# The first K and V weight tiles are asked for without waiting for the first chunk of x

### What is the reference?

```python
x = x + _L0_attn_ref(_layernorm(x, axis=-1), Wr, Wk, Wv, Wo, decay, ln_w)
x = x + _L0_ffn_ref(_layernorm(x, axis=-1), W, b, lora_down, lora_up, down_aux, up_aux)

# attention part, x is (4, 4096, 1024), all weights 1024 x 1024
r = jax.nn.sigmoid(jnp.einsum('btd,ed->bte', x, Wr))
k = jnp.einsum('btd,ed->bte', x, Wk)
v = jnp.einsum('btd,ed->bte', x, Wv)
...
kv = k * v
cum = jnp.cumsum(kv / jnp.clip(scale, 1e-10)[None], axis=1)
state = cum * scale[None]
y = _rmsnorm(r * state, ln_w)
return jnp.einsum('btd,ed->bte', y, Wo)
```

### What does the change do?

One wait goes from GpSimd's program. GpSimd issues the loads of K0 and V0 as its first two instructions of the program, where it waited for chunk 0 to land before them. All else, the next weight loads after `rsqrt_first(0)` and `rsqrt_first(1)` too, stays where it is.

```diff
                 e.dma_start(out=dst[:, m * 1024:(m + 1) * 1024], in_=src[m]
                             ).then_inc(s[m], 16)
 
-            e.wait_ge(d_x[0], 16)
             weights(WK, Wk_h, 0, d_wk)
             weights(WV, Wv_h, 0, d_wv)
             rsqrt_first(0)
```

### What does the profiler show before the change?

How to read it: one execution, slowest core, us unless ns; L and a number is a source line. 1 busy time by engine, 2 the same in 40 slices (tenths; PEclk the granted TensorE clock), 3 DMA queues, 4 the chain that set the end, 5 groups by cost and what they waited for, 6 DMA issues and landing times.

```text
span 447.3 us, 7310 instructions; the slowest of 8 cores (446.0 to 447.3 us)
## 1 busy us (share of the span) xinstructions
PE 434.5 (97%) x2314; PEld 208.5 (47%) x2314; DVE 296.0 (66%) x483; ACT 167.3 (37%) x182; POOL 212.4 (47%) x242
## 2 busy tenths in 40 slices
PE   8899999999999999998999999999999999999996
PEld 3464444445444444444445545455454444444443
DVE  1739564465555789996786766867756556664676
ACT  1885554454443522113523515325152142122330
POOL 1664101166666325564746754566663553655210
PEclk9999999999999999999999999999999999999999
DMA  7989952657785812213114133211214112112014
GB/s 203 238 185 176 225 137 53 158 140 171 184 167 163 261 70 96 91 52 93 49 48 140 33 111 96 94 48 49 94 48 141 47 49 94 46 52 71 29 43 188
DMA packets 15957, 49.58 MB, mean 111 GB/s; under 512 B 2202, under 2 KB 2202, under 8 KB 15920
## 3 DMA queue, kind: packets, MB, share of 16 engines
q1 hardware_dynamic: 9072, 31.51, 21.9%
q0 software_dynamic: 6272, 15.52, 17.3%
q10 hardware_dynamic: 576, 2.10, 1.6%
HBM read 47.32 MB, written 8.39 MB: 125 GB/s over the span
## 4 chain that ended last, share of the span: by engine, by line
PE 86%; DMA 5%; DVE 4%; issue 2%; POOL 1%; ACT 1%; SPq 0%; DVEq 0%; POOLq 0%; ACTq 0%
PE PS L359 55%; PE PS L493 12%; PE PS L513 12%; PE PS L327 3%; DMA XT<-x_pre 2%; DMA XR<-x_pre 2%; PE PS L343 2%; ACT lnc L795 1%; PE PS L351 1%; PE PS L474 1%; DVE bn L593 1%; PE PS L457 1%; DVE bn L594 1%; POOL SQ L947 0%; DVE yT L672 0%
## 5 line engine op out<-in xcount | busy, mean ns | idle before, releaser
L359 PE MATMUL PS<-lnT,WV 128*128 128x512 bf16 x496 | 115.0, 379 | 0.6 <-DVE KP L743 0.6
L359 PE MATMUL PS<-lnT,WK 128*128 128x512 bf16 x496 | 115.1, 379 | 0.0
L829 ACT ACTIVATE TH<-PS 128x512 f32<-128x512 f32 x32 | 19.1, 596 | 166.4 <-PE PS L359 166.4
L359 PEld LDWEIGHTS PS<-lnT,WK 128*128 128x128 bf16 x496 | 47.7, 98 | 59.8 <-issue 4.3
L359 PEld LDWEIGHTS PS<-lnT,WV 128*128 128x128 bf16 x496 | 47.9, 98 | 56.0 <-issue 1.1
L359 PE MATMUL PS<-lnT,WR 128*128 128x512 bf16 x256 | 60.5, 379 | 0.0
L493 PE MATMUL PS<-WO,yT 128*128 128x512 bf16 x256 | 57.8, 379 | 0.0
L513 PE MATMUL PS<-WF,ln2T 128*128 128x512 bf16 x256 | 57.7, 379 | 0.0
L924 POOL TENSOR_TENSOR rs<-ve,kconst 128x1 f32<-128x1 f32 x32 | 17.8, 558 | 68.7 <-DVE ve L598 68.7
L795 ACT ACTIVATE lnc<-XT,nb,rs 128x1024 bf16<-128x1024 f32 x27 | 33.4, 1238 | 43.7 <-POOL nb L927 43.7
L750 DVE TENSOR_TENSOR_SCAN STA<-dec,carry,KP 128x512 f32<-128x512 f32 x32 | 45.1, 1411 | 5.5 <-DVE KP L743 5.5
(11 more groups left out here) (101 smaller groups left out, 486.6 us busy)
## 6 DMA issues: line engine op xcount, KB each, us to landing
XT<-x_own SPq DMA_DIRECT2D x18, 512.0 KB, 5.2
XR<-x_own SPq DMA_DIRECT2D x14, 512.0 KB, 3.8
out<-X SPq DMA_DIRECT2D x14, 512.0 KB, 2.7
XT<-x_pre SPq DMA_DIRECT2D x10, 512.0 KB, 8.4
X<-WfT POOLq DMA_DIRECT2D x8, 512.0 KB, 4.1
WK<-WkT POOLq DMA_DIRECT2D x8, 256.0 KB, 12.0
WV<-WvT POOLq DMA_DIRECT2D x8, 256.0 KB, 12.9
WR<-WrT POOLq DMA_DIRECT2D x8, 256.0 KB, 5.6
```

The source lines that it names most:

```text
L359: ins = e.matmul(psum, W[:, m * 1024 + kc * 128: m * 1024 + (kc + 1) * 128], lnT[:, o:o + 512], start=(kc == 0), stop=(kc == 7))
L829: e.activation(out=TH[i % 2][:], in_=bank(0), func=AF.Tanh, scale=0.5).then_inc(a_th, 1)
```

### How long did it take before?

| what | us |
|---|---|
| time, median of 3 runs | 449.69 (449.19 to 452.32) |
| time of the profiled execution | 448.84 |
| span of its slowest core (6) | 447.3 |
| spans of the 8 cores | 446.0 to 447.3 |
| TensorE (matmuls) busy | 434.5 (97%) |
| VectorE busy | 296.0 (66%) |
| GpSimd busy | 212.4 (47%) |
| ScalarE busy | 167.3 (37%) |

### What was predicted before the run?

The prediction took full DMA engines and a busy ScalarE to bound the first 30 us. A start about 2 us later minus 1.1 us won back gave about 0.9 us; 449.7 + 0.9 = 450.6 us, range 448.7 to 453.2.

### Did it help?

New time over old: 1.0057, so slower.

The changed kernel takes 452.96 us (452.73 to 453.17), against 449.69 us (449.15 to 452.32) for the kernel before it in the same comparison: 3.3 us more by the medians, and a ratio of 1.0057 with a 95% interval of 1.0039 to 1.0074. It is slower by about half a per cent. The profiled execution took 453.17 us; its slowest core is now core 5 with a span of 451.6 us (before: core 6, 447.3 us). TensorE's work has not grown (434.2 us busy, 434.5 before), so the 4.3 us of span are mostly time in which it stood idle. The two profiled executions (448.84 and 453.17 us) lie 4.3 us apart and the medians 3.3 us, so differences between these two profiles are about 1 us larger than those between the medians.

A forecast was written before the change was run, and what follows sets the result against it.

The forecast's parts named there:

- chunk 0's 1.5 to 3 us: First chunk load: sharing the DMA engines with the weights, chunk 0 lands 1.5 to 3 us later; ScalarE starts about 2 us later.
- What bounds the stretch: First 30 us, before TensorE runs gapless: full DMA engines and busy ScalarE; the last of chunks 0 to 7 moves the end.
- What K0 and V0 take: Transfers beside chunks 0 to 3: K0 and V0, 0.5 MB, cost some 3.6 us of the DMA engines.
- What ScalarE can win back, 1.1 us: ScalarE's only later idle, 0.88 us before chunk 6 and 0.20 us before chunk 7, can absorb 1.1 us of delay.
- The way to the other side: Chunk 0 keeps its time, chunk 6 lands over 1 us before its 23.50 us statistics; ScalarE's 1.1 us idle goes: 448.6 us.

### Why the forecast had the direction and missed the size

The forecast was 450.6 us, 0.9 us slower, within 448.7 to 453.2; the kernel took 452.96 us, 3.3 us slower. **The main cause of the measured outcome is that chunk 2 is late by about 4.3 us.** Its statistics began at 17.55 instead of 13.2 us (means of the eight cores). Delaying chunk 2 by as much in the kernel before, with no weight moved, gave 454.14 us against 449.87 us, and there the cores' spans followed the lateness nearly one for one (4.6 us for 4.7 us, the fall of TensorE's clock included). That the time lies inside the range, 0.2 us from its upper end, is in part luck: the term that the forecast rested on, chunk 0's 1.5 to 3 us, gives 0.4 to 1.9 us after 1.1 us are won back, and the rest came from a chunk that it did not price.

- **What bounds the stretch** was said rightly: full DMA engines, a full ScalarE, and an end that moves with the last of the chunks 0 to 7. Chunk 7 was turned 4.0 us later on average (33.9 against 29.9 us), and the cores' spans grew by 3.9 us on average.
- **What K0 and V0 take** from the chunks' transfers was seen. From 9.5 to 13.5 us SyncE's queue wrote 0.22 MB (core 5) where it had written 0.75 MB (core 6 of the kernel before). With K0 alone early the kernel took 451.28 us, by the medians half the loss.
- **The step that failed is the term "chunk 0 lands 1.5 to 3 us later", about 2 us.** Chunk 0 was only 0.8 us later (10.3 against 9.5 us, means). K0 is issued at 1.55 us, but on core 5 its queue's first packet starts only after 7.2 us, and by 6.5 us SyncE's queue had already written 0.20 MB. The weights then fell on what came next in SyncE's queue, the identity matrix (128 rows of 256 bytes) and behind it chunk 2, which the forecast did not price: 4.3 us. By the landings, as means of the eight cores, 2.9 of chunk 2's 4.6 us arose between chunk 0 and the identity; how late chunk 2 would be without the identity ahead of it was not tried. Changing chunks 2 and 3 about made chunk 3 the late one and took 451.08 us, while the same exchange in the kernel before did nothing (449.55 against 449.53 us).
- **What ScalarE can win back, 1.1 us,** was about right. On core 6, whose clock stayed at 1.000 in both profiles, chunk 2's statistics began 3.14 us later (16.73 against 13.59 us) and chunk 7's turn 1.98 us later (32.46 against 30.48 us): 1.16 us came back. On the eight cores together 4.3 us at chunk 2 became 4.0 us at chunk 7's turn, for the clock's fall worked against it. With the gaps filled by matmuls of zeros, so that the clock stayed, chunk 2 was as late (17.6 us) and chunk 7's turn at 33.3 us, 3.5 us later than before: 0.9 us came back, and the clock takes 0.6 us. By the profiles the sum is then 4.3 - 0.9 + 0.6 = 4.0 us, beside 3.9 us by which the spans grew. The forecast's own sum with 4.3 us in place of 2, 4.3 - 1.1 = 3.2 us, meets the 3.3 us of the medians partly by chance, as it leaves the clock out and the two profiles lie 1 us further apart than the medians.
- **TensorE's clock was not in the sum.** Behind an idle 3.82 us on core 5 the granted clock was 0.69 of full in the next 5.5 us. With the gaps filled by matmuls of zeros the clock stayed, and the kernel still took 452.00 us, 2.5 us more than before: by the medians about 1 us is the clock's, at chunk 7's turn 0.6 us, and its share is not settled. The Trainium skill ("TensorE: Matmul & The Clock Gate", section "What's actually happening") says that an idle TensorE drops to half its rate; the trace agrees, with a granted clock of 0.50 from 26 to 28 us on core 5.
- **The way to the other side,** chunk 6 rid of competition, landing sooner and giving 448.6 us, did not come. VectorE no longer waited for chunk 6, but it came to it at 27.2 us instead of 23.5, since chunk 2 had held up all behind it.

Open stays how exactly the DMA engines divide themselves. In the changed kernel the queues of GpSimd and SyncE had near equal packet counts from 9.5 to 13.5 us (198 and 193), which speaks for turns by packet; ScalarE's queue had 111. The run made for it, with the identity matrix ahead of chunk 0, moved chunk 2 by only 0.35 us and could not tell, since the identity lay ahead of chunk 2 either way.

### What carries over to other kernels?

Before a load is moved earlier, list the requests that are queued behind others at that moment, and price the last of them that the work needs in order, not the first: the one in front may be well under way before the newcomer's first packet. Look at small transfers in that list too: here the 32 KB of the identity matrix landed 3.7 us later, and chunk 2 waited behind it. A load that nobody waits for yet is not free while the DMA engines are full, and a wait that looks idle may be what keeps it out of the way. Then subtract the idle time that the next engine in the chain has left (1.1 us of ScalarE here), since only that much can be won back.

### What did the runs show of the hardware?

- GpSimd's queue starts late. K0 was issued at 1.55 us in the change, and its queue's first packet began between 7.2 and 7.5 us on core 5. In the kernel before it was issued at 10.09 us, and the first began between 13.6 and 13.8 us on core 6.
- A small transfer can hold up a queue out of all proportion. The identity matrix, 32 KB in rows of 256 bytes, asked for ahead of chunk 0, made chunk 0 2.3 us later (12.6 against 10.3 us, means).
- The clock's fall was not the same on all cores. In the changed kernel core 6 stood idle 3.65 us before chunk 2's turn and kept 1.000, and its span was 448.9 us; core 5, idle 3.82 us at the same place, fell, and its span was 451.6 us. Core 0, idle only 2.38 us there, was at 0.50 from 24 to 26 us. So the length of this gap alone does not tell which core falls.
